# Odd tiles of the last batch's output projection go to a second PSUM bank

### What does this kernel compute?

```python
# block 0: cross-attention over 77 context rows, 16 heads of 32
out = softmax(q @ k.T / sqrt(32)) @ v
x = x + (out @ Wp + bp)
# block 1: masked self-attention over 512 rows, a second cross-attention, an MLP
x = x + g_msa * (self_attention(ln(x)) @ attn_out_W)
x = x + g_x * (cross_attention(ln(x), ctx) @ co_W)
x = x + g_mlp * (gelu(ln(x) @ mlp_W1 + mlp_b1) @ mlp_W2 + mlp_b2)
```

### Which lines change?

In the last batch of each attention phase (`b` is a plain number, B - 1), odd tiles of the projection are written to `score_ps[0]`, which the scores no longer use then, and VectorE reads them from there. TensorE then waits, for tile 1, for VectorE's last read of that bank by the scores; for tiles 2 and 3, for the multiplication of tile t - 2; and for tile 0, for the last one of the batch before.

```diff
--- before.py
+++ after.py
@@ -673,6 +673,10 @@
             mask_u8, mask_add, ones = sb("mask_u8", [1, B * L], U8), sb("mask_add", [P, B, HG, L], BF16), sb("ones", [P, P], BF16)
         dense, score_ps, turn_ps = [ps(f"dense{n}") for n in range(2)], [ps(f"score{n}") for n in range(2)], [ps(f"turn{n}") for n in range(2)]
         att_ps, out_ps = ps("att"), ps("out")
+
+        def out_bank(b, t):
+
+            return score_ps[0] if isinstance(b, int) and b == B - 1 and t % 2 else out_ps
         bq_in, keys_zeroed, mask_done = (k.shared.enter_context(nc.semaphore(f"x{layer}_{x}")) for x in ("bq_in", "keys_zeroed", "mask_done"))
         mask_in = bq_in
         mask_zeroed = k.shared.enter_context(nc.semaphore(f"x{layer}_mask_zeroed"))
@@ -995,7 +999,7 @@
                     dve.wait_ge(c.gate_in.sem, c.gate_in.at(0, 1) if layer == 0 else c.gate_in.at(b + 1, 1))
                 dve.wait_ge(c.projected.sem, c.projected.at(n0, t + 1))
                 dve.wait_ge(c.added.sem, c.added.at(n0, t - 1))
-                dve.tensor_tensor(gated[:, t % 2, :], out_ps[:, :], gate[:, :], gate_op).then_inc(c.gated.sem, 1)
+                dve.tensor_tensor(gated[:, t % 2, :], out_bank(b, t)[:, :], gate[:, :], gate_op).then_inc(c.gated.sem, 1)
 
             def weights(i):
                 if layer == 0:
@@ -1081,9 +1085,14 @@
                 if t == 0 and half == 0:
                     pe.wait_ge(wt.low_done, 2 * KC)
                     pe.wait_ge(c.att_low.sem, c.att_low.at(n0, NG))
-                if half == 0:
+                if half == 0 and isinstance(b, int) and b == B - 1:
+                    if t == 1:
+                        pe.wait_ge(c.shifted.sem, c.shifted.at(n0, STEPS - 1))
+                    else:
+                        pe.wait_ge(c.gated.sem, c.gated.at(n0, max(t - 1, 0)))
+                elif half == 0:
                     pe.wait_ge(c.gated.sem, c.gated.at(n0, t))
-                last = split_matmul(pe, out_ps[:, :], [(ah[par][:, ch, t * P:(t + 1) * P], al[par][:, ch, t * P:(t + 1) * P]) for ch in range(KC)],
+                last = split_matmul(pe, out_bank(b, t)[:, :], [(ah[par][:, ch, t * P:(t + 1) * P], al[par][:, ch, t * P:(t + 1) * P]) for ch in range(KC)],
                                     [(woh[:, ch, :], wol[:, ch, :]) for ch in range(KC)], half, 2)
                 if half:
                     last.then_inc(c.projected.sem, 1)
@@ -1478,7 +1491,7 @@
                     dve.wait_ge(gate_in.sem, gate_in.at(b, 1))
                 dve.wait_ge(projected.sem, projected.at(b, t + 1))
                 dve.wait_ge(added.sem, added.at(b, t - 1))
-                dve.tensor_tensor(gated[:, t % 2, :], out_ps[:, :], gate[:, :], ALU.mult).then_inc(gated_done.sem, 1)
+                dve.tensor_tensor(gated[:, t % 2, :], out_bank(b, t)[:, :], gate[:, :], ALU.mult).then_inc(gated_done.sem, 1)
 
             schedule(dve, weights, next_weights, 1, head, tail, nothing, nothing, nothing, dense_out, norm_in, norm, nothing, nothing, norm_low, qk_split, nothing, project_out)
 
@@ -1574,9 +1587,14 @@
                     if t == 0:
                         pe.wait_ge(wo_in, 16)
                         pe.wait_ge(att_out.sem, att_out.at(b, 2 * NG))
-                    pe.wait_ge(gated_done.sem, gated_done.at(b, t))
+                    if not (isinstance(b, int) and b == B - 1):
+                        pe.wait_ge(gated_done.sem, gated_done.at(b, t))
+                    elif t == 1:
+                        pe.wait_ge(masked.sem, masked.at(b, 2 * HS - 1))
+                    else:
+                        pe.wait_ge(gated_done.sem, gated_done.at(b, max(t - 1, 0)))
                 for ch in (2 * half, 2 * half + 1):
-                    last = pe.matmul(out_ps[:, :], att[:, ch, t * P:(t + 1) * P], wo[:, ch, :], start=ch == 0, stop=ch == KC - 1)
+                    last = pe.matmul(out_bank(b, t)[:, :], att[:, ch, t * P:(t + 1) * P], wo[:, ch, :], start=ch == 0, stop=ch == KC - 1)
                 if half:
                     last.then_inc(projected.sem, 1)
 
```

### Where does the old version spend its time?

One profiled execution on the slowest core, in us unless ns is written; L12 is line 12 of the kernel. 1 busy time (PEld: TensorE's weight loads), 2 busy tenths in 40 slices (PEclk: granted clock), 3 DMA queues, 4 the chain that ended last, 5 costly groups with the idle time before them and its releaser, 6 DMA issues. The chain is left out here.

```text
span 2653.0 us, 45332 instructions
## 1 busy us (share of the span) xinstructions
PE 2468.6 (93%) x13712; PEld 1838.1 (69%) x13712; DVE 1588.8 (60%) x4096; ACT 1247.1 (47%) x2692; POOL 1003.9 (38%) x1234
## 2 busy tenths in 40 slices
PE   7789999868999999999998789999899999999997
PEld 4357677556776767667675467776678888888886
DVE  3168788656667666667676377778544434443442
ACT  1155555328787777878777355455331111111110
POOL 0024444346666566666665324444301101110111
PEclk9889999889999999999999899999999999999998
DMA  9511122233233332423333011313231101100110
GB/s 276 153 66 58 62 93 79 94 99 102 68 89 81 92 100 60 113 66 93 80 105 112 22 59 65 102 63 107 85 118 52 52 0 51 51 29 22 51 36 16
DMA packets 129476, 207.42 MB, mean 78 GB/s; under 512 B 39903, under 2 KB 40672, under 8 KB 129264
## 3 DMA queue, kind: packets, MB, share of 16 engines
q1 hardware_dynamic: 119023, 171.36, 22.0%
q0 software_dynamic: 10240, 33.56, 3.4%
HBM read 115.87 MB, written 38.65 MB: 58 GB/s over the span
## 5 line engine op out<-in xcount | busy, mean ns | idle before, releaser
L1467 DVE CUSTOM_DVE_ANT_0 s_scores<-s_ps_score,s_mask_add 128x512 f32<-128x512 f32 x512 | 333.4, 685 | 257.2 <-PE s_ps_score L1547 247.1
L1342 POOL TENSOR_SCALAR s_probs<-s_probs,s_inv 128x512 f32<-128x512 f32 x512 | 350.0, 697 | 266.5 <-DVE s_inv L1474 265.6
L1383 ACT ACTIVATE s_probs<-s_scores,s_low_score 128x512 f32<-128x512 f32 x512 | 366.8, 721 | 88.8 <-DVE s_low_score L1467 68.3
L1392 ACT COPY s_probs_t<-s_ps_turn 128x512 f32<-128x512 f32 x512 | 272.3, 583 | 129.6 <-PE s_ps_turn L1557 129.5
L1726 ACT ACTIVATE m_hid<-m_ps_hid,m_b 128x512 f32<-128x512 f32 x128 | 88.3, 690 | 508.8 <-PE m_ps_hid L104 472.4
L859 POOL TENSOR_TENSOR x_probs<-x_probs,x_inv 128x308 f32<-128x308 f32 x256 | 198.4, 778 | 330.8 <-DVE x_inv L972 329.1
L1557 PEld LDWEIGHTS s_ps_turn<-ident,s_probs 128*128 128x128 f32 x2048 | 232.8, 142 | 109.7 <-POOL s_probs L1342 51.4
L1557 PE MATMUL s_ps_turn<-ident,s_probs 128*128 128x128 f32 x2048 | 273.2, 277 | 29.2 <-ACT s_probs_t L1392 23.4
L1755 DVE CAST m_hh<-m_hid 128x512 fp32r<-128x512 f32 x128 | 57.0, 445 | 358.5 <-ACT m_hid L1726 358.5
L910 ACT ACTIVATE x_probs<-x_scores 128x308 f32<-128x308 f32 x256 | 118.0, 461 | 326.9 <-DVE x_scores L982 326.6
L104 PE MATMUL m_ps_hid<-k_xh,k_w 128*128 128x512 f32 x768 | 250.8, 392 | 2.7 <-ACT m_hid L1726 1.5
(11 more groups left out here) (163 smaller groups left out, 5125.1 us busy)
## 6 DMA issues: line engine op xcount, KB each, us to landing
s_stack<-s_high_part SPq DMA_DIRECT2D x512, 64.0 KB, 2.0
x_after_cross<-k_res POOLq DMA_DIRECT2D x64, 256.0 KB, 2.4
norm_x<-x_after_cross SPq DMA_DIRECT2D x16, 1024.0 KB, 7.9
s_stack<-s_with_cos SPq DMA_DIRECT2D x256, 64.0 KB, 2.0
k_res<-x_after_cross SPq DMA_DIRECT2D x16, 1024.0 KB, 6.1
p_w<-L_xcond_adaLN_W SPq DMA_DIRECT2D x9, 1024.0 KB, 14.2
norm_x<-x SPq DMA_DIRECT2D x8, 1024.0 KB, 5.3
k_res<-x SPq DMA_DIRECT2D x8, 1024.0 KB, 5.3
```

The source lines that it names most:

```text
L1342: pool.tensor_scalar(tile, tile, inv[:, n % PR:n % PR + 1], 0.0, ALU.mult, ALU.add).then_inc(probs_done.sem, 1)
L1383: act.activation(probs[:, n % PR, :], scores[:, n % 2, :], ACT.Exp, bias=low_score[:, n % PR:n % PR + 1], scale=-1.0, accum_out=sums[:, n ...
L1392: act.copy(probs_t[:, r, 2 * i:2 * i + 2, :], turn_ps[i][:, :].rearrange("p (c n) -> p c n", c=2)).then_inc(turned_out.sem, 1)
L1467: dve.tensor_tensor_reduce(scores[:, n % 2, :], score_ps[n % 2][:, :], mask_add[:, 2 * half + n % 2, :], 1.0, BIG, ALU.add, ALU.min, low_s ...
```

### How fast was the old version?

| | |
|---|---|
| device time, median of 3 runs | 2653.86 us (2650.39 to 2654.8) |
| profiled execution, its own time | 2654.66 us |
| its span | 2653.0 us |
| mean granted clock of TensorE | 0.973 |
| TensorE matmul busy | 2468.6 us (93%) |
| VectorE busy | 1588.8 us (60%) |
| ScalarE busy | 1247.1 us (47%) |
| GpSimd busy | 1003.9 us (38%) |

### Did it help?

Run time stayed within half a per cent, down by 0.17%.

The changed kernel took 2648.7 us, the median of 22 runs (2642.98 to 2653.12), against 2653.78 us (2649.6 to 2659.26) for the kernel before in 22 runs of its own. The ratio is 0.9983, with a 95% interval of 0.9976 to 0.9989. That is 5.1 us off the median, and 2.9 to 6.4 us by the interval. The spans of the two profiled executions differ by 5.7 us.

A forecast was written before the change was run, and what follows sets the result against it. TensorE was taken to bound the kernel where the change acts. Removed waits of 3.1 us in the self-attention and 5.6 us in the cross-attention gave 8.7 us, perhaps 0.6 more, off 2653 us: 2645.0 us, range 2641.5 to 2649.5.

The forecast's parts named there:

- What a wait costs: Last batch's output tiles: 1.04 us at three self-attention places, 0.93 us at six cross-attention places, together 8.7 us.
- VectorE and GpSimd keep up: At the closer output tiles of each phase's last batch, both engines keep pace, VectorE needing 0.69 us a tile.
- These standstills move forward whole and give nothing back: Behind the phases, weight casts, the mask's 8.76 us and the MLP's bias load start earlier, with no gain lost.
- The rival it named: TensorE's granted clock falls in the closer stretch of tiles, time stays at 2653 us; within 0.2% had chance 0.15.
- faster by over 0.2%: Outcome for the whole kernel's time, chance 0.82, against 0.15 for within 0.2% and 0.03 for slower.

### Why was the prediction right in its direction and high in its size?

The main cause of the measured outcome: the nine waits of TensorE for VectorE are gone and their 9.6 us with them, but only 5.1 us arrive at the end, because TensorE's granted clock falls to 1.2 GHz behind two short pauses that follow the second and the third boundary; the second of these pauses is also 0.5 us longer. With those pauses filled by products that nobody reads, the changed kernel took 2641.53 us, 0.9951 of before, while the same products left the kernel before at 0.9996. The granted clock of the runs says the same: 0.9728 on average in the kernel before (33 runs), 0.9706 in the changed one (22 and 11 runs), 0.9740 with the pauses filled.

**What a wait costs: right, a little small.** The prediction read the pitch of the tiles (4.48 us in the self-attention, 3.83 in the cross-attention) against the pitch without a wait, 3.44 and 2.90 us, and had 8.7 us for nine waits, perhaps 0.6 more. The tiles now follow at 3.43 and 2.80 us, and the waits are worth 9.6 us. The cross-attention's 2.90 us was read from a tile that itself began behind a pause, which is the 0.1 us a tile that was missing.

**VectorE and GpSimd keep up: right.** VectorE waits 2.1 us (cross-attention) or 2.7 us (self-attention) for each tile behind a removed wait and needs 0.69 us for it.

**"These standstills move forward whole and give nothing back": this step failed.** The prediction took it that what follows each boundary (the casts, the mask's 8.76 us, the bias load) would only start earlier, at the same length and with nothing slower behind it. The 8.76 us between the self-attention and the second cross-attention did move forward whole, to the hundredth. But the time goes back behind the standstills:

- At the start of the MLP, TensorE waits for the biases after its first 24 products. That pause was 1.48 us in the kernel before and 2.03 us with the change, since the load took 6.26 us and not 5.70. Behind it the next 24 products ran partly at 1.2 GHz, 7.33 us and not 5.74. Pause and clock together are the 2.1 us that this stretch got longer. With the change in the second cross-attention alone it was the same (7.37 us), and the kernel took 2654.09 us against 2653.91, the whole gain of 3.2 us gone within an interval of 2.4 us.
- In the first batch of the second cross-attention, TensorE waits 2.73 us for VectorE in every kernel. In both traces of the changed kernel the clock fell behind that pause and once more 34 us later. The stretch from the end of the self-attention's tiles to the last tiles of the second cross-attention took 5.0 us more than before in the first of these traces; 3.2 us of it came behind that pause (4.9 us in the other trace), the rest near the end of the phase, where stretches at 1.2 GHz lay differently. With the change in the self-attention alone the kernel took 2653.41 us, a gain of 0.5 us. Its one trace shows no such fall, but it was the fastest of eleven runs, and the mean clock of the eleven was 0.9715 against 0.9728 before, which is worth up to 3.6 us.
- With the change in the first cross-attention alone all of its gain stayed: 2650.68 us, 3.2 us less.

The Trainium skill, in "TensorE: Matmul & The Clock Gate", section "HAM oscillation — how this bites in real kernels", tells of a kernel whose products start at the lower clock after each wait for a load. The traces agree for the MLP's bias load, 7.33 us for 24 products behind the pause of 2.03 us against 5.74 us behind that of 1.48 us.

**The rival it named came close, at the wrong place.** The prediction's way to no gain was a clock that falls in the closer stretch of tiles. The tiles behind the removed waits ran at the full clock, 2.80 us each in the second cross-attention. The first tile there ran mostly at 1.2 GHz, but did so before the change too (4.96 us and 5.47 us). What the change added fell behind the tiles. The median of 2648.7 us lies inside the range of 2641.5 to 2649.5 us, near its upper end, and 3.7 us above the forecast of 2645.0 us. The gain is 0.17%, so "faster by over 0.2%", which had a chance of 0.82, did not come about.

What stays open: why the bias load got longer. With the old waits right ahead of it, it took 5.70, 5.98, 5.71 and 5.95 us in four traces, with the new ones 6.26, 6.26, 6.29 and 5.98. In the changed kernel a residual store of 256 KB is issued 0.4 us ahead of it, in the kernel before 1.5 us ahead, but that alone doesn't explain it: the filled changed kernel has the same 0.4 us and a load of 5.98 us, and with the first cross-attention alone it is 1.5 us and again 5.98. No run isolated the reason. Nor did one isolate why a pause of 2.73 us brings the clock down in one kernel and not in another. The pause is the same, and only what lies ahead of it moved. And no run filled one pause without the other.

### What carries over to other kernels?

A wait removed ahead of a boundary is worth its time only if TensorE's later pauses don't get longer or fall differently: list the pauses over a microsecond behind the place, with the granted clock behind each, before the gain is counted whole. Where such a pause must stay, products whose result nobody reads can hold the clock; here 16 of them, some 4 us of work placed inside idle time, brought the changed kernel from 0.998 to 0.995 of the kernel before. A change that saves the same in three places should be timed in each alone, since the same 3.2 us stayed in one and vanished in two.

### What did the runs show of the hardware?

TensorE's clock fell to 1.2 GHz behind pauses of 2.03 and 2.06 us (three traces of three) and stayed at 2.4 GHz behind pauses of 1.48 and 1.75 us at the same place (three of three). Behind one of 2.73 us it fell in two traces and held in four. In these five falls it came between the end of the pause and 1.5 us into renewed work, and lasted 3.4 us each time; some 34 us behind the pause of 2.73 us came a second stretch of 3.4 or 6.8 us in both traces. The length of the pause doesn't decide alone: at the last tiles of the second cross-attention TensorE works at 1.2 GHz behind a pause of 1.48 us in all eight traces. The mean granted clock of an execution follows the change too, 0.9728 before and 0.9706 after, and with it the time. The time of one kernel scatters by up to 10 us (2649.6 to 2659.26 for the kernel before), and between the two traces of the changed kernel the largest step, 4.7 us, lies ahead of the first boundary, where one has 13.7 us at 1.2 GHz and the other none; the filled changed kernel stayed within 2.8 us in its six runs.
